# Local attention layers: the last four query and key tiles get their rotary partner by a transfer instead of a second projection, and the shift products move to the layer's begin

**Profiler page.** One profiled execution on the slowest core, in us unless ns is written; L12 is line 12 of the kernel. 1 busy time (PEld: TensorE's weight loads), 2 busy tenths in 40 slices (PEclk: granted clock), 3 DMA queues, 4 the chain that ended last, 5 costly groups with the idle time before them and its releaser, 6 DMA issues. The chain is left out here.

```text
span 371.7 us, 5894 instructions; the slowest of 8 cores (369.0 to 371.7 us)
## 1 busy us (share of the span) xinstructions
PE 342.0 (92%) x2110; PEld 170.0 (46%) x2110; DVE 244.1 (66%) x486; ACT 207.4 (56%) x463; POOL 137.5 (37%) x140
## 2 busy tenths in 40 slices
PE   5988789999999999799999899789999999999995
PEld 3554222333233324443343566455356765356763
DVE  0599896887476442479898447827668647768642
ACT  2761243463564676376666377332698472598463
POOL 5067535354200000008998102205765202855400
PEclk9999999999999999999999999899999999999999
DMA  6585990000000000566865000000130000120000
GB/s 160 166 219 117 314 301 18 1 0 3 2 0 0 1 2 0 167 206 227 288 229 184 0 2 1 2 0 0 30 71 4 2 1 0 30 65 8 3 2 28
DMA packets 9893, 26.52 MB, mean 71 GB/s; under 512 B 1596, under 2 KB 5180, under 8 KB 9084
## 3 DMA queue, kind: packets, MB, share of 16 engines
q1 hardware_dynamic: 9720, 26.01, 23.8%
q10 hardware_dynamic: 144, 0.13, 0.1%
HBM read 22.01 MB, written 2.95 MB: 67 GB/s over the span
## 5 line engine op out<-in xcount | busy, mean ns | idle before, releaser
L792 ACT ACTIVATE probs<-psum 128x512 f32<-128x512 f32 x64 | 37.6, 596 | 39.6 <-PE psum L612 34.7
L882 DVE TENSOR_REDUCE row_max<-psum 128x1 f32<-128x512 f32 x64 | 40.9, 683 | 11.8 <-PE psum L592 11.5
L1051 POOL TENSOR_TENSOR hidden_parts<-hidden_gated,hidden_parts 128x512 f16<-128x512 f32 x26 | 34.6, 1362 | 20.1 <-ACT hidden_parts L1135 20.1
L2125 ACT ACTIVATE l_probs<-psum,l_negmax,l_rq 128x128 f32<-128x128 f32 x64 | 28.4, 458 | 5.5 <-DVE l_negmax L2223 5.5
L1135 ACT ACTIVATE hidden_parts<-hidden_gated 128x512 f16<-128x512 f32 x32 | 19.5, 625 | 13.4 <-DVE hidden_gated L1228 12.0
L503 POOL TENSOR_TENSOR rot<-turned_halves 128x512 f32<-128x512 f32 x16 | 20.4, 1296 | 16.6 <-DVE turned_halves L876 16.6
L509 POOL TENSOR_TENSOR rot_lo<-rot,rot_hi 128x512 f16<-128x512 f32 x16 | 18.3, 1155 | 18.2 <-ACT rot_hi L785 18.2
L1820 POOL TENSOR_TENSOR l_probs<-l_probs,l_prob_inverse 128x256 f32<-128x256 f32 x32 | 18.9, 612 | 16.6 <-DVE l_prob_inverse L2228 16.6
L610 PE MATMUL psum<-rot_hi,angle_hi 128*128 128x512 f16 x64 | 24.6, 385 | 0.0
L611 PE MATMUL psum<-rot_lo,angle_hi 128*128 128x512 f16 x64 | 24.3, 379 | 0.0
L612 PE MATMUL psum<-rot_hi,angle_lo 128*128 128x512 f16 x64 | 24.3, 379 | 0.0
(11 more groups left out here) (349 smaller groups left out, 827.3 us busy)
## 6 DMA issues: line engine op xcount, KB each, us to landing
values<-gate_rows SPq DMA_DIRECT2D x10, 512.0 KB, 7.0
l_weights<-in_l_weights SPq DMA_DIRECT2D x2, 2075.5 KB, 12.9
keys<-in_keys SPq DMA_DIRECT2D x1, 2048.0 KB, 12.8
values<-in_values SPq DMA_DIRECT2D x1, 2048.0 KB, 19.5
values<-values SPq DMA_DIRECT2D x14, 128.0 KB, 2.3
l_consts<-in_l_consts SPq DMA_DIRECT2D x1, 1104.0 KB, 7.5
ss_weights<-in_ss_weights SPq DMA_DIRECT2D x1, 949.0 KB, 6.5
q_slots<-values SPq DMA_DIRECT2D x6, 128.0 KB, 4.2
```

What stands on the lines that cost most here:

```text
L792: nc.scalar.activation(probs[(4 * t + j) % 3][:, 2 * pair + rr], score_banks(t, j, pair)[rr], ACT.Exp, scale=SCALE).then_inc(exped, 1)
L882: nc.vector.tensor_reduce(row_max[:, k, pair, rr:rr + 1], rough_banks(u, k)[rr], AX_X, ALU.max).then_inc(maxed, 1)
L1051: nc.gpsimd.tensor_tensor(hg_parts[x % (BEHIND + 1)][:, 1], hg[x % BEHIND][:], hg_parts[x % (BEHIND + 1)][:, 0], ALU.subtract).then_inc(po ...
L2125: last = nc.scalar.activation(probs[u % 2][:, slot], score[u % 2][n][:, P * e:P * e + P], ACT.Exp, bias=negmax[u % 2][:, slot:slot + 1], s ...
```

**Starting point.**

| | us |
|---|---|
| median of 3 runs | 374.44 |
| lowest, highest | 374.12, 417.89 |
| the profiled execution's own time | 373.53 |
| its span in the profile, slowest core (all cores 369.0 to 371.7) | 371.7 |
| TensorE matmuls busy | 342.0 (92%) |
| VectorE busy | 244.1 (66%) |
| ScalarE busy | 207.4 (56%) |
| GpSimd busy | 137.5 (37%) |

**Computes.**

```python
def rotary_xpos(q, k):
    ...
    q = q * cos * scale + rotate_half(q) * sin * scale      # rotate_half: [x1, x2] -> [-x2, x1]
    k = k * cos / scale + rotate_half(k) * sin / scale
    return (q, k)
def _layer(x, wqkv, qs, ksc, wo, lg, lb, w1, b1, w2, b2):
    h = shift_token(x)
    q, k, v = jnp.split(h @ wqkv, 3, axis=-1)               # 8 heads of 64
    q = l2norm(q) * qs
    k = l2norm(k) * ksc
    q, k = rotary_xpos(q, k)
    o = local_attention(q, k, v)                            # window 64, softmax(8 q k^T)
    x = x + o @ wo
    h = layer_norm(shift_token(x)) * lg + lb
    a, g = jnp.split(h @ w1 + b1, 2, axis=-1)
    return x + (a * gelu(g)) @ w2 + b2
```

**Patch.** Tiles 4 to 7 of `PROJECTIONS` (the last two of the queries and of the keys) are projected once. The rows of a head are laid out so that a feature and its rotary partner are neighbours; the product with the sine is written to SBUF, and two transfers, one for the even and one for the odd rows, write it with neighbours exchanged into a tile of its own. The sum becomes a subtraction of that tile, on GpSimd for tiles 4 and 5 and on VectorE for 6 and 7, whose cosine product stays in PSUM. The exchanged weight columns shrink from 1024 to 512, so there are eight pieces to split instead of ten. The shift products now stand ahead of the warm products, of which three are left. The orders of the operations on each engine change as shown.

```diff
...
-SPLIT_BESIDE = range(2, 2 + 3 * 10, 3)
+SPLIT_BESIDE = range(2, 2 + 3 * 8, 3)
...
-L_SPLIT = 5 * INNER
+L_SPLIT = 4 * INNER
 HX_SCALE = 2.0 ** 4
 QKV_SCALE = WEIGHT_SCALE * HX_SCALE
 L_PIECES = L_SPLIT // T
-L_COLS = 4 * INNER + INNER + NT * P + 2 * HID + 3 * P + 13
+L_COLS = L_SPLIT + NT * P + 2 * HID + 3 * P + 13
...
-        at += INNER * q + 2 * INNER * half
+        at += 2 * INNER + 2 * P * q if half else INNER * q
         return self.parts[:, :, at:at + n]
...
 PROJECTIONS = ((0, 0), (0, 1), (1, 0), (1, 1), (0, 2), (0, 3), (1, 2), (1, 3))
+BY_TWO = 4
+ALONE_BANKS = (0, 2, 1, 3)
+ADD_ON_VECTOR = (6, 7)
...
             return PROJECTIONS.index((q, mm))
+
+        def bank_of(i):
+            return bank[2 * (i % 2)] if i < BY_TWO else bank[ALONE_BANKS[i - BY_TWO]]
+
+        def summed(l, i):
+            q, mm = PROJECTIONS[i]
+            return k_summed if q else q_summed, NT * l + mm + 1
         with nc.Block() as block:
             @block.sync
             def _(sp):
                 for l in range(DEPTH):
+                    for k in range(2 * NT - BY_TWO):
+                        i = BY_TWO + k
+                        sp.wait_ge(sines, (2 * NT - BY_TWO) * l + k + 1)
+                        if l:
+                            sp.wait_ge(*summed(l - 1, i))
+                        for n in range(2):
+                            sp.dma_start(exchanged[k][n:P:2], th[i % TH][1 - n:P:2, 1]).then_inc(exchange_here[k], 16)
                     for j in range(NT):
...
                             pool.wait_ge(k_done, NT * l + mm - 1)
-                        nc.gpsimd.tensor_tensor(tsum[mm % 2][:] if q else qf[:, mm], th[i % TH][:, 0], th[i % TH][:, 1],
-                                                ALU.add).then_inc(k_summed if q else q_summed, 1)
+                        to = tsum[mm % 2][:] if q else qf[:, mm]
+                        if i < BY_TWO:
+                            nc.gpsimd.tensor_tensor(to, th[i % TH][:, 0], th[i % TH][:, 1], ALU.add).then_inc(k_summed if q else q_summed, 1)
+                        else:
+                            pool.wait_ge(exchange_here[i - BY_TWO], 32 * (l + 1))
+                            nc.gpsimd.tensor_tensor(to, th[i % TH][:, 0], exchanged[i - BY_TWO][:], ALU.subtract).then_inc(k_summed if q else q_summed, 1)
                     def normalise_keys(mm):
                         pool.wait_ge(k_inverse, NT * l + mm + 1)
                         pool.wait_ge(k_summed, NT * l + mm + 1)
                         nc.gpsimd.tensor_tensor(kf[:, mm], tsum[mm % 2][:], rinv[mm % 2][:], ALU.mult).then_inc(k_done, 1)
-                    for i in range(5):
+                    for i in range(4):
                         add_halves(i)
                     normalise_keys(0)
+                    normalise_keys(1)
+                    add_halves(4)
                     add_halves(5)
-                    normalise_keys(1)
-                    add_halves(6)
-                    add_halves(7)
                     normalise_keys(2)
...
                         if i >= 2:
-                            pe.wait_ge(halves, 2 * NT * l + i - 1)
-                        for half in range(2):
-                            last = multiply(bank[2 * (i % 2) + half], w.columns(q, half, P * mm, P), hx_parts, parts)
+                            pe.wait_ge(halves, 2 * NT * l + (i - 1 if i < BY_TWO else (3, 4, 3, 4)[i - BY_TWO]))
+                        if i < BY_TWO:
+                            for half in range(2):
+                                last = multiply(bank[2 * (i % 2) + half], w.columns(q, half, P * mm, P), hx_parts, parts)
+                        else:
+                            last = multiply(bank_of(i), w.columns(q, 0, P * mm, P), hx_parts, parts)
                         if 2 in parts:
...
                         if u < 2:
-                            pe.wait_ge(halves, 2 * NT * l + 2 * NT - 1 + u)
+                            pe.wait_ge(halves, 2 * NT * l + 5 + u)
+                            pe.wait_ge(*summed(l, 6 + u))
                         else:
...
                         pe.wait_ge(gated, 2 * CHUNKS)
-                    keep_warm(8, bank[6][:, 0:3 * P])
                     pe.wait_ge(w.here, 16)
+                    shift_biases()
+                    keep_warm(3, bank[6][:, 0:3 * P])
                     pe.wait_ge(set_up, 2)
...
                         project(i, range(2, 3))
-                    shift_biases()
                     project(2)
                     project(3)
                     key_norms(0)
                     project(4)
                     key_norms(1)
                     project(5)
+                    project(6)
                     pe.wait_ge(biases, 2 * l + 2)
                     values(0)
-                    project(6)
                     query_norms()
+                    project(7)
                     values(1)
-                    project(7)
                     key_norms(2)
...
                         if i >= TH:
-                            before, mm = PROJECTIONS[i - TH]
-                            if before:
-                                dve.wait_ge(k_summed, NT * l + mm + 1)
-                            else:
-                                dve.wait_ge(q_summed, NT * l + mm + 1)
-                        nc.vector.scalar_tensor_tensor(out=th[i % TH][:, 1], in0=bank[2 * (i % 2) + 1], scalar=w.vec[:, 2 * q + 1:2 * q + 2],
-                                                       in1=consts.tables[:, 2 * q + 1], op0=ALU.mult, op1=ALU.mult)
-                        dve.wait_ge(squared, 2 * NT * l + i + 1)
-                        nc.vector.scalar_tensor_tensor(out=th[i % TH][:, 0], in0=bank[2 * (i % 2)], scalar=w.vec[:, 2 * q:2 * q + 1],
-                                                       in1=consts.tables[:, 2 * q], op0=ALU.mult, op1=ALU.mult).then_inc(halves, 1)
+                            dve.wait_ge(*summed(l, i - TH))
+                        gain = w.vec[:, 2 * q:2 * q + 1]
+                        if i < BY_TWO:
+                            nc.vector.scalar_tensor_tensor(out=th[i % TH][:, 1], in0=bank[2 * (i % 2) + 1], scalar=w.vec[:, 2 * q + 1:2 * q + 2],
+                                                           in1=consts.tables[:, 2 * q + 1], op0=ALU.mult, op1=ALU.mult)
+                            dve.wait_ge(squared, 2 * NT * l + i + 1)
+                        else:
+                            dve.wait_ge(squared, 2 * NT * l + i + 1)
+                            nc.vector.scalar_tensor_tensor(out=th[i % TH][:, 1], in0=bank_of(i), scalar=gain, in1=consts.tables[:, 2 * q + 1],
+                                                           op0=ALU.mult, op1=ALU.mult).then_inc(sines, 1)
+                        to = bank_of(i) if i in ADD_ON_VECTOR else th[i % TH][:, 0]
+                        nc.vector.scalar_tensor_tensor(out=to, in0=bank_of(i), scalar=gain, in1=consts.tables[:, 2 * q],
+                                                       op0=ALU.mult, op1=ALU.mult).then_inc(halves, 1)
+
+                    def add_halves(i):
+                        q, mm = PROJECTIONS[i]
+                        dve.wait_ge(halves, 2 * NT * l + i + 1)
+                        dve.wait_ge(exchange_here[i - BY_TWO], 32 * (l + 1))
+                        dve.wait_ge(k_done, NT * l + mm - 1)
+                        nc.vector.tensor_tensor(tsum[mm % 2][:], bank_of(i), exchanged[i - BY_TWO][:], ALU.subtract).then_inc(k_summed, 1)
...
                     nc.vector.tensor_scalar(ssq[:], q_ss_ps, 1e-24 * QKV_SCALE ** 2, None, ALU.max).then_inc(q_ss_read, 1)
+                    turn_halves(7)
                     read_key_norm(2)
-                    turn_halves(7)
+                    add_halves(6)
                     dve.wait_ge(rq_turned, l + 1)
                     nc.vector.tensor_scalar(rq[:].rearrange("p (a n e) -> p a e n", n=2, e=2),
                                             rq_ps.rearrange("p (a e n) -> p a e n", e=2, n=Q_COLS)[:, :, :, 0:2], 1.0, None, ALU.mult).then_inc(rq_ready, 1)
+                    add_halves(7)
                     maxima(0)
...
     for k, g in enumerate((i["L1_ffn_q_scale"], i["L1_ffn_k_scale"])):
-        vec[:, :, 2 * k] = np.tile(g, (1, 2))
-        vec[:, :, 2 * k + 1] = np.tile(np.roll(g, LD // 2, axis=1), (1, 2))
+        vec[:, :, 2 * k] = np.tile(in_pairs(g), (1, 2))
+        vec[:, :, 2 * k + 1] = exchanged(vec[:, :, 2 * k])
     vec[:, :, 4] = i["L1_ffn_ln_g"]
     vec[:, :, 5] = i["L1_ffn_ln_b"]
     for ch, (at, rows) in enumerate(HC):
         vec[:, 0:rows, 6 + ch] = i["L1_ffn_b1"][:, at:at + rows]
         vec[:, 0:rows, 9 + ch] = i["L1_ffn_b1"][:, HID + at:HID + at + rows]
     vec[:, :, 12] = i["L1_ffn_b2"]
-    d["l_weights"] = np.concatenate([w[:, :, 0:2 * INNER], halves(w[:, :, 0:INNER]), halves(w[:, :, INNER:2 * INNER]), w[:, :, 2 * INNER:],
+    w_qk = in_pairs(w[:, :, 0:2 * INNER])
```

(18 more changed lines are left out.)

**Outcome.** The edit cost 1.4% of the run time.

| | us |
|---|---|
| the changed kernel, median of 4 runs (377.02 to 382.12) | 379.71 |
| the kernel before, median of three of its four runs (374.12 to 375.24) | 374.44 |
| ratio, with its 95% interval | 1.0144 (1.0106 to 1.0181) |
| the profiled execution of the changed kernel: time, span of its slowest core | 382.12, 380.3 |

The account below looks back on a forecast made before the run. The prediction took the chain through query sums, ScalarE's inverse norms, first scores and VectorE's first row maximum to bound each local layer. 374.4 + 2.8 (1.1 and 0.3 us, two layers) - 0.5 gave about 376.7 us, range 371.8 to 380.0.

Parts of the forecast that it names:

- the longer way to the first scores: Head of each of the two local layers: a later first maximum, 1.1 us, and a delayed first projection, 0.3 us, per layer.
- some tenths: Expert phase: taken off the forecast time for its lighter work, 0.5 us in the sum.
- Splitting two pieces fewer is hidden in the expert phase: Expert phase: splitting two weight pieces fewer was held to be hidden there; the lighter phase was credited some tenths.
- The shift products at the begin: Local layer's begin: they and three warm products replace eight warm ones, delaying the first projection by about 0.3 us.
- The exchange: VectorE ahead of the first maximum: added operations and two transfers for tiles 6 and 7 delay it by 1.1 us.
- That 2.8 us of TensorE work leave the layer almost without shortening it: TensorE in each local layer: twelve products, 2.8 us, are removed, but little of that was the last wait.
- The rival: Local layers: earlier query norms and transfers well under 2.3 us start the first maximum 1 us earlier per layer: 372.5 us.

**Why the prediction was wrong.**

The forecast was 376.7 us, 1.4 us per layer for the longer way to the first scores less some tenths. Measured were 379.71 us, 5.3 us above the kernel before instead of 2.3. That the direction and the range held is luck: at full clock the changed layers turned out 0.3 us shorter in all, not 2.8 us longer, and the loss came from two places that the sum had at nothing or as a small gain.

- **The main cause, not foreseen: TensorE's clock in the local layers, and an earlier demand for weights in the expert phase.** The expert phase splits one piece of the local layers' weights beside every third expert. With the first piece of the second layer's weights back beside expert 17 the kernel took 377.18 us. With the shift products and eight warm products put back instead, it took 377.5 us. With both it took 374.74 us (ratio to the kernel before 1.0032, where the whole change had 1.0144). With twelve more warm products in the two gaps of TensorE ahead of the first scores it took 373.76 us, the time of the kernel before (ratio 0.9993, 0.997 to 1.0017). So by the ratios 4 of the 5 us belong to those two edits, and about 1 us to the clock in the gaps.
- **"Splitting two pieces fewer is hidden in the expert phase", less 0.5 us: this step failed.** Fewer pieces is less work, but the pieces are numbered through both layers, so with four per layer instead of five the second layer's first one moves from expert 17 to expert 14. There its transfer had not landed in any core of the changed kernel's trace, ScalarE stood 2.4 to 5.6 us, and the narrowing of the experts' tiles stood behind it. The phase's mean over the cores went from 37.1 to 38.8 us. The kernel before with this move, and four pieces of the first layer closed up for it, took 378.38 us against 374.53. Only where the transfer landed early, in two cores of the kernel with the shift products put back, was the phase shorter, by 0.9 us.
- **The shift products at the begin, 0.3 us per layer: mis-sized, and the clock was overlooked.** At full clock they cost 0.5 us in the first layer and 0.2 in the second. (Three of eight warm products are three eighths of their 1.46 us, not a third, but that is less than 0.1 us.) What cost more is that twelve products of one column and three wide ones, after an idle 1.43 us, took the place of eight products of 384 columns. In five of eight cores the granted clock fell to 1.2 GHz, and twelve projections took 4.26 us instead of 2.75. The kernel before with this order alone took 377.32 us against 374.07. The second layer was spared at its begin; there the products of the layer before run right up to it.
- **The exchange, 1.1 us per layer: wrong in size and in sign.** The path was read rightly, since the subtraction of tile 7 stands right before the first maximum. But with shift products and split put back the first maximum comes 20.84 us into the layer, 0.15 us earlier than before, where the sum had 22.1. Of the 1.3 us between, 0.65 came ahead of the exchange: the sum began at the copy of the first values as it stood in the old trace, 14.9 us into the layer, and with fewer projections ahead of it that copy ends at 14.3. Another 0.2 us came because the sum added whole durations, while VectorE's operations follow each other every 0.66 us and not 0.74: the sine of tile 7 starts 16.8 us in and not 17.7. The rest is mostly the landing, 2.0 to 2.1 us instead of 2.3.
- **That 2.8 us of TensorE work leave the layer almost without shortening it: right,** as the undisturbed layer went from 57.8 to 57.6 us. That they would leave TensorE waiting was not seen: it waits 1.10 us for the query norms, where it waited 0.36 before, and 0.62 us for the first subtraction, and there the clock falls in some cores, at 1.3 us each.
- The rival, a first maximum 1 us earlier per layer and 372.5 us, came true only in its direction and by 0.15 us, and not at all in the time of the changed kernel.

How the slowest of eight cores adds up was not in the forecast either. The cores differ in which waits and falls they get, and the core on which they add up to most sets the time: in the profiled run of the changed kernel core 4, with the longest expert phase (41.7 us) and a first layer of 61.2 us.

**What to carry to other kernels.**

When a list of background jobs gets shorter, look at where each remaining job now stands: a job that waits for a transfer on an in-order engine stops everything behind it. (The Trainium skill, "Trainium Architecture — The Big Picture", section "Inside one NeuronCore": each engine has its own instruction stream; here a wait of 5.57 us in ScalarE's held up GpSimd and TensorE.) Work taken from the busiest engine brings nothing where a chain through others ends last, and it may leave gaps. Products that look like filler can be what holds the clock: here twelve products of one column and three wide ones in place of eight wide ones didn't hold it in five of eight cores. Test a bundle of edits by putting them back one at a time and together, and look at the granted clock of every core, not of one.

**What the runs showed of the hardware.**

- Below its full level the granted clock was 1.2 GHz. A stretch of 3.4 us at that level cost 1.3 us when it came about 20 us into a local layer and 1.7 us at its begin; one of 6.8 us at the begin made the first layer 61.2 us long instead of 58.1.
- Whether a core falls at a given place differs between cores that run the same program with the same gaps: at the begin of the first layer, after an idle 1.43 or 1.44 us in every core, five of eight fell in the changed kernel, and five of eight, partly other ones, in the kernel before with the shift products moved.
- A gap of 1.10 us and one of 0.62 us, with 0.66 us of small products between them, were followed by a fall in five of eight cores in the second layer and in one of eight in the first; gaps of 0.23 and 0.18 us in the same places gave none in eight.
- Transfers of 128 KB from SBUF to SBUF, two for each tile between every second row and its neighbour, landed in 2.0 us at the median; the other transfers of 128 KB in the same kernel, of `values`, took 2.4 us.
